# Gathered rows moved one at a time: 14 groups of edges on two engines instead of 6 on one

### Which function is being tuned?

```python
h = relu(layernorm(x))
l0, l1 = h[:, :64] @ W_l1_0, einsum(h[:, 64:], W_l1_1)   # the table, one row of 160 per node
w = relu(edge_attr_10 @ W_fc1) @ W_fc2                   # 192 weights per edge
y0, y1 = l0[src], l1[src]                                # the gather, one row of 640 bytes per edge
m0 = w0 * y0 * e0;           m1 = (w1 * y0)[:, :, None] * e1[:, None, :]
m2 = (w2 * e0)[:, :, None] * y1;   m3 = w3 * einsum(y1, e1)
s = segment_sum(m, dst)                                  # per node
x + node_vec1 * (h @ W_si + 0.5 * s @ W_l2)
```

### What was edited?

Fourteen quads instead of six get their rows by single transfers: eight from SyncE with six rows in a turn, six from ScalarE with four rows in a turn, at the end of its work for a quad. Each of the two engines has one landing buffer for itself and starts on its next quad once VectorE has used the one before. The number of quads with indirect gathers falls from 779 to 771, that of raw quads stays 21. The ring in the first stage for raw rows grows from seven quads to nine.

```diff
--- before.py
+++ after.py
@@ -11,8 +11,8 @@
 GE = G * 128
 SPAN = 64
 NRAW = 21
-NROW = 6
-RB = 4
+BY_SP, SP_ROWS = 8, 6
+BY_ACT, ACT_ROWS = 6, 4
 
 
 def plan(n_nodes, n_edges):
@@ -55,10 +55,25 @@
 def single(n_nodes, n_edges):
 
     nt, ng = plan(n_nodes, n_edges)
-    raw = [g for k, g in raws(n_nodes, n_edges)]
-    n = min(NROW, len(raw))
-    some = [raw[(i + 1) * len(raw) // n - 1] + 15 for i in range(n)] if n else []
-    return [g for g in some if g < ng - 1]
+    taken = [g for k, g in raws(n_nodes, n_edges)]
+    out = []
+    for n, back in ((BY_SP, 6), (BY_ACT, 20)):
+        mine = []
+        for i in range(n if len(taken) >= 3 else 0):
+            g = (i + 1) * ng // n - back
+            while g > 0 and min(abs(g - h) for h in taken) < 4:
+                g -= 1
+            if g > (mine[-1] if mine else 0) + 20:
+                mine.append(g)
+                taken.append(g)
+        out.append(mine)
+    return out
+
+
+def batch_rows(lists):
+
+    return [(i, n, b, w) for lst, w in zip(lists, (SP_ROWS, ACT_ROWS)) for i, n in enumerate(lst)
+            for b in range(-(-GE // w))]
 
 
 def build(nc, a, n_nodes, n_edges):
@@ -85,9 +100,11 @@
     RAW = raws(n_nodes, n_edges)
     NR = len(RAW)
     ROW = single(n_nodes, n_edges)
-    row_of = {g: i for i, g in enumerate(ROW)}
-    NRC = -(-len(ROW) * (GE // RB) // 128)
-    NRB = 7
+    row_of = {g: (e, i) for e in range(2) for i, g in enumerate(ROW[e])}
+    place_of = {(n, b): k for k, (i, n, b, w) in enumerate(batch_rows(ROW))}
+    NRC = -(-len(place_of) // 128)
+    RW = max(SP_ROWS, ACT_ROWS)
+    NRB = 9
     CR = C + 1
     raw_of = {g: r for r, (k, g) in enumerate(RAW)}
     NCH = SPAN // 16
@@ -112,7 +129,7 @@
 
         x = sb("x", [128, NT, C])
         src_raw = sb("src_raw", [128, max(NR, 1) * G], i32)
-        src_row = sb("src_row", [128, max(NRC, 1), RB], i32)
+        src_row = sb("src_row", [128, max(NRC, 1), RW], i32)
         src = sb("src", [128, NG * G], i32)
         rel = sb("rel", [128, NG, G])
         pos = sb("pos", [128, NT, NCH])
@@ -156,7 +173,7 @@
         hs = sb("hs", [100, 4, GE])
         E = sb("E", [128, 3, 2 * C])
         NZ = 2 * NCH * 448
-        ZD = sb("ZD", [128, NZ + 2 * NCH * 128])
+        ZD = sb("ZD", [128, max(NZ + 2 * NCH * 128, NRB * G * CR)])
         Z = ZD[:, 0:NZ].rearrange("p (b k c) -> p b k c", b=2, k=NCH)
         D = ZD[:, NZ:NZ + 2 * NCH * 128].rearrange("p (b k c) -> p b k c", b=2, k=NCH)
         ring = ZD[:, 0:NRB * G * CR].rearrange("p (b t c) -> p b t c", b=NRB, t=G)
@@ -782,7 +799,8 @@
             s_rt = sem("s_rt")
             s_rk = sem("s_rk")
             s_rp = sem("s_rp")
-            s_rw = [[sem(f"s_rw{i}_{u}") for u in range(2)] for i in range(len(ROW))]
+            NSR = [-(-len(ROW[e]) // 2) for e in range(2)]
+            s_rw = [[[sem(f"s_rw{e}_{i}_{u}") for u in range(2)] for i in range(NSR[e])] for e in range(2)]
             lone = [psc[:, :, :].rearrange("p q c -> p (q c)")[:, 0:G * C].rearrange("p (t c) -> p t c", t=G),
                     H[:, 1, :].rearrange("p (t c) -> p t c", t=G)]
 
@@ -856,33 +874,35 @@
                     SP.wait_ge(s_ra, r - 1)
                 SP.dma_start(back[:, r % 2, :, :].rearrange("p t c -> p (t c)"), W[r, :, :]).then_inc(s_rl[r % 2], 16)
 
-            def rows(i, b):
-
+            def rows(eng, e, i, b):
+
+                w = (SP_ROWS, ACT_ROWS)[e]
                 if b == 0:
                     if i == 0:
-                        SP.wait_ge(s_si, 16)
-                        SP.wait_ge(s_tp, 2 * NQ)
+                        eng.wait_ge(s_si, 16)
+                        eng.wait_ge(s_tp, 2 * NQ)
                         for c in range(3):
-                            SP.wait_ge(s_T[c], 16 * ((NQ + 2 - c) // 3))
-                    if i >= 2:
-                        SP.wait_ge(s_p, 2 * ROW[i - 2] + 2)
-                c, p = divmod(i * (GE // RB) + b, 128)
-                regs = [SP.alloc_register(f"row{i}_{b}_{k}") for k in range(RB)]
-                SP.load(regs, src_row[p:p + 1, c, :])
-                for k in range(RB):
-                    t, n = divmod(b * RB + k, 128)
+                            eng.wait_ge(s_T[c], 16 * ((NQ + 2 - c) // 3))
+                    else:
+                        eng.wait_ge(s_p, 2 * ROW[e][i - 1] + 2)
+                c, p = divmod(place_of[(ROW[e][i], b)], 128)
+                n = min(w, GE - b * w)
+                regs = [eng.alloc_register(f"row{e}_{i}_{b}_{k}") for k in range(n)]
+                eng.load(regs, src_row[p:p + 1, c, 0:n])
+                for k in range(n):
+                    t, m = divmod(b * w + k, 128)
                     v = bass.RuntimeValue.of_register_unchecked(regs[k]).with_bounds(min_val=0, max_val=NP - 1)
-                    SP.dma_start(lone[i % 2][n:n + 1, t, :], T[bass.ds(v, 1), :]).then_inc(s_rw[i][t // 2], 16)
+                    eng.dma_start(lone[e][m:m + 1, t, :], T[bass.ds(v, 1), :]).then_inc(s_rw[e][i % NSR[e]][t // 2], 16)
                 for r in regs:
-                    SP.free_register(r)
-
-            def batches(g):
+                    eng.free_register(r)
+
+            def batches(e, g):
 
                 out = []
-                for i, h in enumerate(ROW):
-                    lo, hi = (ROW[i - 1] - 4 if i else 2), h - 4
+                for i, h in enumerate(ROW[e]):
+                    lo, hi = (ROW[e][i - 1] + 2 if i else 2), h - 3
                     if lo <= g < hi:
-                        n = GE // RB
+                        n = -(-GE // (SP_ROWS, ACT_ROWS)[e])
                         out += [(i, b) for b in range((g - lo) * n // (hi - lo), (g + 1 - lo) * n // (hi - lo))]
                 return out
 
@@ -905,8 +925,8 @@
                     load_ea(g // 2 + 4)
                 for j in at(g, 6):
                     store_rows(j)
-                for i, b in batches(g):
-                    rows(i, b)
+                for i, b in batches(0, g):
+                    rows(SP, 0, i, b)
                 for c in range(NCH):
                     if PAIR and lead[c] == g:
                         SP.wait_ge(s_pl, L - 1)
@@ -996,6 +1016,8 @@
                     raw_fore(r)
                 for r in raw_at(g, 3):
                     raw_rear(r)
+                for i, b in batches(1, g):
+                    rows(AC, 1, i, b)
 
 
             def slot(g, u):
@@ -1019,7 +1041,7 @@
             def weigh(g, u):
                 nt = len(tiles(g, u))
                 w = three[slot(g, u)][:, 0:192 * nt].rearrange("p (t c) -> p t c", t=nt)
-                from_ = lone[row_of[g] % 2] if g in row_of else Y[:, g % NB, :, :]
+                from_ = lone[row_of[g][0]] if g in row_of else Y[:, g % NB, :, :]
                 y = from_[:, 2 * u:2 * u + nt, :]
                 p = P[:, g % 2, 2 * u:2 * u + nt, :].rearrange("p t (s c) -> p t s c", s=2)
                 V.tensor_tensor(p[:, :, :, 0:64], w[:, :, 0:128].rearrange("p t (s c) -> p t s c", s=2),
@@ -1072,7 +1094,8 @@
                     if g in raw_of:
                         V.wait_ge(s_ro, 5 * raw_of[g] + 5)
                     elif g in row_of:
-                        V.wait_ge(s_rw[row_of[g]][u], 16 * 256)
+                        e, i = row_of[g]
+                        V.wait_ge(s_rw[e][i % NSR[e]][u], 16 * 256 * (i // NSR[e] + 1))
                     else:
                         V.wait_ge(s_y[g % NB][u], fetched(g, u))
                     weigh(g, u)
...
```

More of the change, by code:

```diff
@@ L1373, in lay_out @@
         src_raw[r * G:(r + 1) * G] = src.reshape(-1, 128)[g * G:(g + 1) * G]
[L1374 to L1377, removed]
+    each = batch_rows(single(n_nodes, n_edges))
+    src_row = np.zeros((max(-(-len(each) // 128), 1) * 128, max(SP_ROWS, ACT_ROWS)), np.int32)
+    for k, (i, g, b, w) in enumerate(each):
+        some = src[g * GE + b * w:min(g * GE + (b + 1) * w, (g + 1) * GE)]
+        src_row[k, :len(some)] = some
     far = np.full(len(tile) + SPAN, -(1 << 20), np.int32)
@@ L1382, in lay_out @@
     return {
-        "src_row": np.ascontiguousarray(src_row.reshape(-1, 128, RB).transpose(1, 0, 2)), "xp": xp, "xa": np.concatenate([xp, avec], axis=1), "src_raw": np.ascontiguousarray(src_raw.T), "avec": np.ascontiguousarray(avec.reshape(NT, 128).T), "src_t": np.ascontiguousarray(src.reshape(-1, 128).T),
+        "src_row": np.ascontiguousarray(src_row.reshape(-1, 128, src_row.shape[1]).transpose(1, 0, 2)), "xp": xp, "xa": np.concatenate([xp, avec], axis=1), "src_raw": np.ascontiguousarray(src_raw.T), "avec": np.ascontiguousarray(avec.reshape(NT, 128).T), "src_t": np.ascontiguousarray(src.reshape(-1, 128).T),
         "dst_t": np.ascontiguousarray(dst.reshape(-1, 128).T), "bases": bases.reshape(1, -1), "pos": pos.astype(np.int32),
```

### What does the profiler show before the change?

The page is one execution under the profiler, slowest core; times in us unless marked ns, Lnnn a source line. Parts: engine busy times, 40 slices in busy tenths (PEclk is TensorE's granted clock), DMA queues, the critical chain, the costliest instruction groups (busy, mean ns, idle before and its releaser), DMA issues.

```text
span 5253.7 us, 67469 instructions
## 1 busy us (share of the span) xinstructions
PE 3883.7 (74%) x17464; PEld 2244.1 (43%) x17464; DVE 1996.8 (38%) x7424; ACT 1073.8 (20%) x2487; POOL 3032.9 (58%) x3203
## 2 busy tenths in 40 slices
PE   4667777777778777677777777777777776777777
PEld 3444444444444444344444444444444444444444
DVE  4333333333333333333333333333333333333333
ACT  3212212121121212122121212212122121212212
POOL 5555565555656555555556565555555555565554
PEclk7677767677777777777677777777677777777777
DMA  7444434443444434334444343444343444444444
GB/s 231 113 108 105 113 103 108 104 113 104 113 110 106 113 101 109 99 102 111 110 105 113 101 115 103 111 109 106 102 108 102 112 110 104 112 106 110 108 109 106
DMA packets 725181, 581.64 MB, mean 111 GB/s; under 512 B 393834, under 2 KB 648126, under 8 KB 724414
## 3 DMA queue, kind: packets, MB, share of 16 engines
q1 hardware_dynamic: 568800, 308.24, 21.6%
q0 software_dynamic: 153552, 262.31, 20.5%
q10 hardware_dynamic: 2446, 6.71, 0.4%
HBM read 421.86 MB, written 155.04 MB: 110 GB/s over the span
## 4 chain that ended last, share of the span: by engine, by line
another core or an unknown queue 42%; PE 28%; DVE 14%; issue 9%; ACT 3%; SPq 2%; DMA 1%; ACTq 0%; DVEq 0%
PE bank L1105 11%; DVE R L1028 7%; PE bank L639 6%; DVE R L1025 5%; PE bank L1118 5%; PE bank L1095 3%; ACT hs L925 2%; PE bank L682 2%; DVE ZD L624 1%; SPq L875 1%; ACT E L931 1%; DVE bank L1011 1%; PE bank L662 1%; DMA s_tiles<-E 0%
## 5 line engine op out<-in xcount | busy, mean ns | idle before, releaser
L819 POOL DMA_INDIRECT R<-l_table,src x3115 | 2951.8, 948 | 2117.4 <-DVE R L1028 1276.9
L1105 PE MATMUL bank<-w,hs 100*128 100x192 f32 x6446 | 1732.9, 421 | 746.2 <-DVE R L1028 498.9
L1105 PEld LDWEIGHTS bank<-w,hs 100*128 100x128 f32 x6446 | 1420.2, 250 | 1212.7 <-issue 968.6
L1025 DVE TENSOR_TENSOR R<-bank,R 128x256 f32<-128x256 f32 x1600 | 669.5, 418 | 2773.9 <-remote 2057.3
L931 ACT ACTIVATE E<-bank 128x320 f32<-128x320 f32 x806 | 352.2, 438 | 3140.0 <-remote 1907.7
L1028 DVE TENSOR_TENSOR R<-bank,R 128x192 f32<-128x192 f32 x3200 | 977.6, 347 | 0.0
L1118 PE MATMUL bank<-R 128*32 128x320 f32 x6448 | 812.9, 573 | 99.0 <-issue 56.9
L1095 PE MATMUL bank<-ea,w1s 10*100 10x512 f32 x1612 | 604.2, 834 | 3.8 <-DMA ea<-in_ea_p 2.9
L925 ACT ACTIVATE hs<-bank 100x512 f32<-100x512 f32 x806 | 436.8, 595 | 511.2 <-PE bank L1095 215.1
L639 PE MATMUL bank<-ZD 128*128 128x448 f32 x776 | 438.7, 724 | 79.5 <-issue 73.8
L639 PEld LDWEIGHTS bank<-ZD 128*128 128x128 f32 x776 | 192.6, 262 | 359.9 <-issue 352.4
(11 more groups left out here) (109 smaller groups left out, 961.3 us busy)
## 6 DMA issues: line engine op xcount, KB each, us to landing
s_tiles<-E SPq DMA_DIRECT2D x806, 160.0 KB
R<-l_table,src POOLq DMA_INDIRECT x3115
ea<-in_ea_p SPq DMA_DIRECT2D x403, 96.0 KB
ZD<-s_tiles SPq DMA_DIRECT2D x392, 96.0 KB, 2.2
ZD<-s_tiles SPq DMA_DIRECT2D x97, 320.0 KB
psc<-l_table SPq DMA_DIRECT2D x1536, 0.6 KB
H<-l_table SPq DMA_DIRECT2D x1536, 0.6 KB
ZD<-s_tiles SPq DMA_DIRECT2D x391, 48.0 KB, 2.3
```

The source lines that it names most:

```text
L819: PL.indirect_dma_start(out=Y[:, g % NB, t, :], out_offset=None, in_=T, in_offset=bass.IndirectOffsetOnAxis(ap=src[:, k:k + 1], axis=0),). ...
L1025: V.tensor_tensor(p[:, :, :, 0:64], w[:, :, 0:128].rearrange("p t (s c) -> p t s c", s=2), y[:, :, 0:64].unsqueeze(2).to_broadcast([128, n ...
L1105: m = PE.matmul(b[:, o * 192:(o + 1) * 192], hs[:, g % 4, t * 128:(t + 1) * 128], w2[:, :], start=True, stop=True, skip_group_check=True)
```

### How fast was the old version?

| | |
|---|---|
| median of 3 runs | 5256.58 us |
| the profiled execution | 5257.67 us |
| its span in the profile | 5253.7 us |
| TensorE busy | 3883.7 us (74%) |
| GpSimd busy | 3032.9 us (58%) |
| VectorE busy | 1996.8 us (38%) |
| ScalarE busy | 1073.8 us (20%) |
| mean granted TensorE clock | 0.729 |
| DMA engines busy, 250 to 5000 us | 42% |

### What happened to the run time?

New time over old: 1.1645, so slower.

The changed kernel takes 6120.89 us (median of 10 runs, 6091.19 to 6141.24), the kernel before 5254.42 us beside it (10 runs). The ratio is 1.1645, with a 95% interval of 1.1618 to 1.1672: 16% slower.

What follows compares the result with a forecast made beforehand. The prediction took the long stage as bound by the indirect gathers: 5256.6 us, less 51 for eight quads out of their queue, plus 10 for ScalarE's delays, makes 5215 us, range 5192 to 5262 us.

Steps and rivals of the forecast that it cites:

- The gather queue sets the pace: Long stage: indirect gathers, not GpSimd's issue or TensorE, set the pace, at 1.608 us each, 6.43 us per quad of four.
- SyncE's own load rises only from 3072 to 4096 rows, in turns of six instead of four: SyncE's single-row transfers: the added rows were named as a small rise, with no time of their own in the sum.
- the three turns of the timeline: SyncE's turns of four rows, 1.5 to 5.3 us, from which ScalarE was taken as occupied some 4.5 us of 6.4.
- I take 10 us off: ScalarE's new row turns: relu and evacuations come later when quads follow quickly, TensorE waits; 10 us lost.
- 8 x 6.43 = 51 us: Indirect gather queue: eight quads taken out at 6.43 us each, saving 51 us.
- I let them cost little: The 4096 added single-row transfers: they go through other queues at 42% DMA share, so no cost was entered.
- The way to a slower kernel: ScalarE's turns take 5.3 us, 6.6 us per quad with its other work; some 5330 us; slower had chance 0.16.
- The larger ring in the first stage: First stage's ring for raw rows: counted as nothing, as the table has to be there anyway.

### Why was the prediction wrong?

The main cause: SyncE ran out of time. The change gives it 4096 rows instead of 3072 to copy by single transfers, in three instructions each (a register operation, a move, the transfer), and a load of row numbers for each turn of six rows. Its work, summed from one instruction to the next, grew from 4510 us of 5254 to 5741 us of 6121. The stores of the sums, the loads for the next quads (groups of 512 edges) and those for finished node tiles, all in the same queue behind the rows, came late: a store began 11.05 us after its sum was ready, where it had been 2.95 us. With as many transfers but none of SyncE's register operations, moves and loads of row numbers the kernel took 5202.91 us (one run), 1.0057 of the kernel before, where the change stands at 1.1645.

Point by point:

- "The gather queue sets the pace" of the kernel before: true in part. VectorE's wait for rows was the longest wait there, 211.5 us in a stretch of 500. But SyncE was in work for 4510 us of 5254 already, and with as many indirect gathers and SyncE's six quads moved to ScalarE the kernel took 0.9948 of the time before. After the change the gather queue doesn't set the pace: TensorE idled 926.9 us ahead of the placing of node tiles (79.5 us before).
- "SyncE's own load rises only from 3072 to 4096 rows, in turns of six instead of four": this is the step that failed. The load was named and not priced. SyncE issues nothing that counts as busy, so the page shows no share for it, but the three turns of the timeline that the prediction itself used (2.87, 5.31 and 1.50 us) average 3.2 us; 768 of them are some 2500 us before any other issue, and the trace has 3008 us with the loads of row numbers. A third more rows is over 1000 us more in a queue whose largest wait summed to only 516.6 us. The turns of six saved nothing on top: a load of six row numbers took 1.20 us up to the first row, one of four 0.54 us, and all turns together 4349 us. With SyncE's eight quads alone, and no row on ScalarE, the kernel took 5698.48 us, 1.0989 of the kernel before; with six quads in turns nearly as long it took only 1.0065. It is the sum of the work and not the length of a turn.
- "I take 10 us off" for ScalarE, whose evacuations would come later: not borne out as long as SyncE has room. With six quads on ScalarE instead of SyncE the ratio was 0.9948, some 25 us faster. That is the gain on SyncE and the cost on ScalarE together; the cost alone was not measured, and ScalarE's queue has 9% of that kernel's chain of waits. The 1.5 to 5.3 us seen for SyncE's turns, counted from the first transfer, did not carry over to ScalarE: counted in the same way its turns took 1.91 us on average, SyncE's 2.96 us before. Only with SyncE full did ScalarE's rows cost much: they took the ratio from 1.0989 to 1.1645, and SyncE's turns of six from 5.74 to 6.32 us.
- "8 x 6.43 = 51 us" saved by fewer gathers: mis-sized. With the eight quads out of the gather queue and no transfers in their place, the gain over ScalarE's six quads alone was 24 us (7 to 41 us). Why only half comes through was not tested.
- "I let them cost little", of the 4096 transfers through other queues: too little. Issued without registers they cost some 80 us (0.9902 to 1.0057, the latter of one run), so the change would have lost a little even with SyncE in work for only 2950 us of 5199. The Trainium skill, page "DMA: Bandwidth & Descriptors", section "Queues, rings and completion order", says that SP and ACT each own one ring on each of the same 16 DMA engines, and no DMA engine of their own. That allows single rows to slow the gathers, but no run here separates this from SyncE's own time, or shows on which of the 16 engines the single rows ran.
- The way to a slower kernel was put on the wrong engine: ScalarE's turns at 5.3 us each, for some 5330 us. Its own figures make more than that, as 0.2 us lost in each of 768 turns, with nothing gained from fewer gathers, is some 154 us on top of 5256.6, about 5410 us. ScalarE's turns took 2.92 us after the change, the load of row numbers included; it was SyncE's that took 6.32 us, and the time went nearly 800 us beyond 5330.
- The larger ring in the first stage, "counted as nothing": the trace agrees. GpSimd's wait for the raw rows' stores was 39.7 us where it had been 41.9 us.

What stays open: in stretches SyncE's instructions are held for about 0.70 us each, 3108 of 16259 after the change and 2687 of 13266 before it, and ScalarE's rarely, 426 of 14375. Why that is so, and why ScalarE's rows lengthen SyncE's turns, is not known. The holds go with GpSimd's unbroken gathers by their place in time, and with half of the gathers left out 939 are left of 3108; how the one acts on the other is not shown. Nor is it shown why a load of six row numbers took twice the time of one of four.

### What carries over to other kernels?

An engine that only issues transfers has no busy share on the page, and can still be the next limit: before giving it more, sum its instructions over the trace, registers and loads of registers included, and compare the sum with what its own queue still waits. Price added work at the rate seen on that engine in that kernel, in its bad stretches too, and do not carry the rate to another engine or to a longer turn. When transfers that all quads depend on share a queue with optional ones, the optional ones delay them as soon as the queue is full; here the kernel was some 25 us faster with the same 3072 rows on an engine whose queue had none of those transfers to issue.

### What was not expected of the hardware?

- SyncE's instructions, register operations, moves and transfers alike, were held to about 0.70 us each in stretches, 3108 of 16259 after the change. Of the register operations for rows none of 1438 was held once GpSimd had paused its indirect gathers for 2 us, and 62% were after 6 to 8 us of gathers without a break. On ScalarE, with the same code for a row, 426 of 14375 instructions were held.
- For a row by register SyncE took 1.06 us on average (4349 us / 4096), ScalarE 0.73 us (2244 us / 3072), loads of row numbers included.
- Loading six row numbers into SyncE's registers had a median of 1.160 us, loading four in the kernel before 0.499 us.
- A SyncE transfer of one row with fixed addresses had a median of 0.252 us in its queue. The Trainium skill, page "Perfetto Trace Analysis", section "DMA Instruction — HWDGE (DVE, Sync)", says that the profiled time of such an instruction ends when the sequencer is free again and leaves out the movement of the data. The run agrees for the loads of finished tiles (L618), whose instruction had a median of 0.488 us and whose data landed a median of 2.4 us after issue; for the single rows it shows no landing times.
